# Two of six bias additions of an attention unit move from VectorE to GpSimd, with the second batch's sum behind the first low part

## What was changed

The bias addition of the two scores tiles that were transposed (additions 2 and 5 of a unit) is taken from VectorE, where it was four instructions a tile that also gave the maxima. GpSimd now adds the bias to a whole tile in one instruction, and VectorE takes the four maxima in one reduction. The first batch's sum stands behind the low part of V in GpSimd's order; the second batch's stands in the next unit behind the low part of that unit's first chunk. SyncE, no longer GpSimd, issues the loads of the third and fourth chunk of the next group's q, k and v weights. ScalarE's order changes in the second unit and at the tail, and VectorE's at the tail.

```diff
 # SyncE
+            def last_qkv(g, c):
+                sp.wait_ge(raw_split, g * (2 * NC) + c - 1)
...
+                sp.dma_start(raw[:, c % 2, 0:HPG * D], rows[:, bass.ds(g * (HPG * D), HPG * D)]).then_inc(last_loaded[c % 2], 16)
+                sp.dma_start(raw[:, c % 2, HPG * D:QKV_W].rearrange("p (a n) -> p a n", a=2), kv).then_inc(last_loaded[c % 2], 16)
+            def last_of_group(g):
+                v = g * QUADS + QUADS - 1
+                turn_v(v)
+                scores_out(v, 0)
+                last_qkv(g + 1, 2)
+                scores_in(v, 0)
+                last_qkv(g + 1, 3)
+                turn_rest(v)
+                turn_second(v)
 # GpSimd
                 for c in range(NC):
                     if c == 2:
                         v_lo_part(g * QUADS - 1)
+                        sum_scores(g * QUADS - 1, 0)
...
                     split(raw[:, c % 2, :], wqkv_hi[:, c, :], wqkv_lo[:, c, :], g * (2 * NC) + SETUP + c + 1)
-                    if c < 2:
-                        load_after(g, c)
+            def sum_scores(u, b):
+                pool.wait_ge(s_in[b], u * 16 + 16)
+                pool.wait_ge(bias_ready, group_count(u))
+                by_head = score_tile(b).rearrange("p (i h c) -> p h i c", i=P // BLK, h=HPG)
+                pool.tensor_tensor(by_head, by_head, bias[:, :, P:SEQ].rearrange("p h (i c) -> p h i c", c=BLK),
+                                   ALU.add).then_inc(scores_summed, 1)
+            def pT_lo_first(u):
+                pT_lo_part(u, 0)
+                sum_scores(u - 1, 1)
+                pT_lo_part(u, 1)
+                pT_lo_part(u, 2)
             def plain_body(u):
-                for c in range(CHUNKS):
+                pT_lo_first(u)
+                for c in range(3, CHUNKS):
                     pT_lo_part(u, c)
                 v_lo_part(u)
+                sum_scores(u, 0)
 # in group(g, last), between the splits of w_o
                     pT_lo_part(u + 1, h)
+                    if h == 0:
+                        sum_scores(u, 1)
...
 # ScalarE
-                    exps(u - 1, 3)
...
+                    if is_second(u):
+                        pT_hi_part(u, 0)
+                    exps(u - 1, 3)
                     exps(u - 1, 4)
-                    pT_hi_part(u, 0)
+                    if not is_second(u):
+                        pT_hi_part(u, 0)
...
 # ScalarE, at the tail
             pT_hi_part(u, 0)
+            pT_hi_part(u, 1)
             normalise(u - 1, 2)
             exps(u - 1, 5)
-            pT_hi_part(u, 1)
+            pT_hi_part(u, 2)
             normalise(u - 1, 3)
             oT_hi_part(u, 0)
-            pT_hi_part(u, 2)
 # VectorE
+            def find_max(u, b):
+                dve.wait_ge(scores_summed, u * 2 + b + 1)
+                n = 4 * (2 * b + 1)
+                dve.tensor_reduce(negmax[:, n:n + HPG], score_tile(b).rearrange("p (i h c) -> p h i c", i=P // BLK, h=HPG),
+                                  AX_XY, ALU.max, negate=True).then_inc(scores_biased, 1)
 # in a unit's body
                     if attn and i == 0:
                         invert_sums(u - 1, 2)
-                        add_bias(u - 1, 5)
+                    if attn and i == 1:
+                        find_max(u - 1, 1)
...
-                add_bias(u, 2)
+                find_max(u, 0)
 # GpSimd at the tail, in the second quarter's additions of the dense bias
+                if j == 1:
+                    sum_scores(UNITS - 1, 1)
 # VectorE at the tail
-            add_bias(u - 1, 5)
             dense_part(1, 1, 0)
             invert_sums(u - 1, 2)
             dense_part(1, 1, 1)
+            find_max(u - 1, 1)
```

More of the change, by code:

```diff
@@ L12 @@
 AX_X = mybir.AxisListType.X
+AX_XY = mybir.AxisListType.XY
 P = 128
@@ L144, in build @@
         raw_loaded = [sem("raw_loaded0"), sem("raw_loaded1")]
+        last_loaded = [sem("last_loaded0"), sem("last_loaded1")]
         assign_loaded = sem("assign_loaded")
@@ L208, in build @@
         s_in = [sem("s_in0"), sem("s_in1")]
+        scores_summed = sem("scores_summed")
         scores_biased = sem("scores_biased")
@@ L449, in turn_first, with turn_rest @@
                 scores_in(v, 0)
+                turn_rest(v)
+            def turn_rest(v):
                 scores_out(v, 1)
@@ L465, in turn_second, with unit @@
                 turn_in(v, 5)
+            def last_qkv(g, c):
+                sp.wait_ge(raw_split, g * (2 * NC) + c - 1)
+                rows = w_qkv[c * P:(c + 1) * P, :]
+                kv = rows[:, NH * D:].rearrange("p (a n) -> p a n", a=2)[:, :, bass.ds(g * D, D)]
+                sp.dma_start(raw[:, c % 2, 0:HPG * D], rows[:, bass.ds(g * (HPG * D), HPG * D)]).then_inc(last_loaded[c % 2], 16)
+                sp.dma_start(raw[:, c % 2, HPG * D:QKV_W].rearrange("p (a n) -> p a n", a=2), kv).then_inc(last_loaded[c % 2], 16)
+            def unit(v):
+                turn_v(v)
+                turn_first(v)
+                turn_second(v)
+            def last_of_group(g):
+                v = g * QUADS + QUADS - 1
+                turn_v(v)
+                scores_out(v, 0)
+                last_qkv(g + 1, 2)
+                scores_in(v, 0)
+                last_qkv(g + 1, 3)
+                turn_rest(v)
+                turn_second(v)
             def turn_v(v):
@@ L499, in _ @@
             turn_second(0)
[L500 to L503, removed]
+            for v in range(1, QUADS - 1):
+                unit(v)
+            last_of_group(0)
+            with sp.Fori(1, NKV - 1) as g:
+                for q in range(QUADS - 1):
+                    unit(g * QUADS + q)
+                last_of_group(g)
+            unit(UNITS - QUADS)
+            turn_v(UNITS - 3)
+            scores_out(UNITS - 3, 0)
+            scores_in(UNITS - 3, 0)
             sp.wait_ge(qkv_mm, PROJ_OUTS * (UNITS - QUADS + 1))
@@ L510, in _ @@
             sp.dma_start(bias_bc[:], b_ffn.rearrange("(a n) -> a n", a=1).broadcast_to([P, HID])).then_inc(bias_loaded, 16)
[L511 to L514, removed]
+            turn_rest(UNITS - 3)
+            turn_second(UNITS - 3)
+            unit(UNITS - 2)
             turn_v(UNITS - 1)
@@ L564, in load_after @@
                 pool.wait_ge(raw_split, g * (2 * NC) + n + 1)
-                if n + 2 < NC:
-                    load_qkv(g, n + 2)
-                elif n + 2 < 2 * NC:
+                if n + 2 < 2 * NC:
                     load_o(g, n + 2 - NC)
@@ L575, in split_qkv @@
                         v_lo_part(g * QUADS - 1)
-                    pool.wait_ge(raw_loaded[c % 2], g * 96 - 96 + 32 * (c // 2 + 1))
+                        sum_scores(g * QUADS - 1, 0)
+                    if c < 2:
+                        pool.wait_ge(raw_loaded[c % 2], g * 64 - 32)
+                    else:
+                        pool.wait_ge(last_loaded[c % 2], g * 32)
                     split(raw[:, c % 2, :], wqkv_hi[:, c, :], wqkv_lo[:, c, :], g * (2 * NC) + SETUP + c + 1)
-                    if c < 2:
-                        load_after(g, c)
             def split_o(g, h):
@@ L585, in split_o @@
                 else:
-                    pool.wait_ge(raw_loaded[h % 2], g * 96 - 32 + 16 * (h // 2 + 1))
+                    pool.wait_ge(raw_loaded[h % 2], g * 64 - 32 + 16 * (h // 2 + 1))
                 split(raw[:, h % 2, 0:HID], wo_hi[:, h, :], wo_lo[:, h, :], g * (2 * NC) + SETUP + NC + h + 1)
@@ L603, in plain_body @@
             def plain_body(u):
-                for c in range(CHUNKS):
+                pT_lo_first(u)
+                for c in range(3, CHUNKS):
                     pT_lo_part(u, c)
                 v_lo_part(u)
+                sum_scores(u, 0)
             def group(g, last):
                 u = g * QUADS
-                for c in range(3):
-                    pT_lo_part(u, c)
+                pT_lo_first(u)
                 pool.wait_ge(scores_biased, g * (BIASED * QUADS))
@@ L635, in group @@
                 v_lo_part(u + 1)
+                sum_scores(u + 1, 0)
                 plain_body(u + 2)
                 if not last:
-                    for c in range(CHUNKS):
+                    pT_lo_first(u + 3)
+                    for c in range(3, CHUNKS):
                         pT_lo_part(u + 3, c)
@@ L667, in _ @@
                     v_lo_part(0)
+                if h == 3:
+                    sum_scores(0, 0)
                 split_o(0, h)
@@ L676, in _ @@
                 v_lo_part(u)
-            for c in range(CHUNKS):
+                sum_scores(u, 0)
+            pT_lo_first(QUADS - 1)
+            for c in range(3, CHUNKS):
                 pT_lo_part(QUADS - 1, c)
@@ L764, in exps @@
                 for _, n, s in head_slices(e):
-                    ins = act.activation(s, s, ACT.Exp, bias=negmax[:, n:n + 1], scale=-1.0, accum_out=rowsum[:, n:n + 1])
+                    ins = act.activation(s, s, ACT.Exp, bias=negmax[:, n:n + 1], scale=1.0 if e % 3 == 2 else -1.0,
```

(7 more changed lines are left out.)

## The computation

```python
x = x + attention(layernorm(x))     # x: 8 x 256 x 512; 32 heads, 8 KV heads, D = 128
#   q, k, v = split(h @ w_qkv)      # 512 x 6144
#   scores  = q @ k.T * D**-0.5 - slope[head] * sqrt(max(i - j, 0)), -inf where j > i
#   out     = softmax(scores) @ v @ w_o
x = x + ffn(layernorm(x))
#   dots  = softmax(h @ centroids.T / 0.1);  hits = dots > 0.01
#   dense = h @ weight.T + bias, kept where the row has a hit and the column's cluster is hit
```

## Baseline

| engine | busy us | share of the span |
|---|---|---|
| PE (TensorE matmul) | 1238.5 | 97% |
| DVE (VectorE) | 787.2 | 62% |
| ACT (ScalarE) | 751.9 | 59% |
| POOL (GpSimd) | 520.2 | 41% |

### Profiler output for the unedited kernel

One profiled execution on the slowest core, in us unless ns is written; L12 is line 12 of the kernel. 1 busy time (PEld: TensorE's weight loads), 2 busy tenths in 40 slices (PEclk: granted clock), 3 DMA queues, 4 the chain that ended last, 5 costly groups with the idle time before them and its releaser, 6 DMA issues.

```text
span 1270.7 us, 21113 instructions
## 1 busy us (share of the span) xinstructions
PE 1238.5 (97%) x5880; PEld 1029.3 (81%) x5880; DVE 787.2 (62%) x2086; ACT 751.9 (59%) x2171; POOL 520.2 (41%) x476
## 2 busy tenths in 40 slices
PE   9899999999999999999999999999999999999988
PEld 8688878887788878887888878888788878888777
DVE  7777656566555565656565566555655566668577
ACT  5776566565555656665556656664566566556443
POOL 4422636226342545226352455325452364233213
PEclk9899999999999999999999999999999999999999
DMA  5543535444453444444443444534444444523203
GB/s 199 178 132 123 161 119 182 140 135 142 152 173 123 141 160 154 157 140 132 165 155 118 161 160 149 166 124 149 142 155 149 138 160 154 168 83 116 92 9 133
DMA packets 205530, 180.71 MB, mean 142 GB/s; under 512 B 12096, under 2 KB 158784, under 8 KB 205504
## 3 DMA queue, kind: packets, MB, share of 16 engines
q1 hardware_dynamic: 199680, 162.04, 38.8%
q0 software_dynamic: 5824, 18.36, 4.9%
HBM read 101.45 MB, written 78.91 MB: 142 GB/s over the span
## 4 chain that ended last, share of the span: by engine, by line
issue 34%; PE 31%; POOL 21%; DVE 5%; ACT 4%; DMA 4%; POOLq 1%; SPq 0%; DVEq 0%; ACTq 0%
PE ps L1385 29%; POOL ring L592 11%; POOL wqkv_lo L551 2%; POOL wo_lo L551 2%; POOL v_lo L598 2%; POOL wqkv_hi L549 2%; ACT prob L765 1%; DMA vT<-turned_s 1%; PE ps L1405 1%; DMA turned<-ring_whole 1%; POOL wo_hi L549 1%; ACT prob L777 1%; POOL raw L557 1%; POOL raw L560 1%; DVE vT L1083 1%
## 5 line engine op out<-in xcount | busy, mean ns | idle before, releaser
L1385 PE MATMUL ps<-xnT,wqkv_hi 128*128 (+2 forms) x1560 | 483.3, 391 | 1.7 <-DVE kT L1005 1.3
L592 POOL TENSOR_TENSOR ring<-ring_whole,pT_hi 128x512 fp32r<-128x512 f32 x189 | 246.1, 1302 | 522.3 <-ACT pT_hi L756 522.0
L1385 PEld LDWEIGHTS ps<-xnT,wqkv_hi 128*128 128x128 f32 x1560 | 289.2, 188 | 67.4 <-DVE kT L1005 6.1
L1385 PE MATMUL ps<-xnT,wqkv_lo 128*128 (+1 forms) x780 | 303.3, 389 | 0.0
L765 ACT ACTIVATE prob<-prob,negmax 128x256 f32<-128x256 f32 (+1 forms) x384 | 177.1, 463 | 187.5 <-DVE negmax L1083 187.5
L1385 PE MATMUL ps<-wo_hi,oT_hi 128*128 128x512 f32 x512 | 200.1, 391 | 0.8 <-DVE acc L1062 0.8
L1385 PE MATMUL ps<-wo_lo,oT_hi 128*128 128x512 f32 x512 | 199.6, 390 | 0.0
L1385 PE MATMUL ps<-wo_hi,oT_lo 128*128 128x512 f32 x512 | 199.2, 389 | 0.0
L756 ACT ACTIVATE pT_hi<-ring_whole 128x512 fp32r<-128x512 f32 x189 | 118.0, 625 | 129.9 <-DMA ring_whole<-turned 88.3
L1062 DVE TENSOR_TENSOR acc<-ps,acc 128x512 f32 (+1 forms) x128 | 88.2, 690 | 146.6 <-PE ps L1385 146.2
L1385 PEld LDWEIGHTS ps<-xnT,wqkv_lo 128*128 128x128 f32 x780 | 146.9, 188 | 30.8
(11 more groups left out here) (155 smaller groups left out, 1788.4 us busy)
## 6 DMA issues: line engine op xcount, KB each, us to landing
turned<-ring_whole SPq DMA_DIRECT2D x189, 256.0 KB, 2.1
ring_whole<-turned SPq DMA_DIRECT2D x189, 256.0 KB, 2.9
turned_v<-vT SPq DMA_DIRECT2D x32, 256.0 KB, 2.0
turned_s<-prob SPq DMA_DIRECT2D x32, 256.0 KB, 2.0
prob<-turned_s SPq DMA_DIRECT2D x32, 256.0 KB, 2.7
turned_s<-vT SPq DMA_DIRECT2D x32, 256.0 KB, 2.0
vT<-turned_s SPq DMA_DIRECT2D x32, 256.0 KB, 3.8
vT<-turned_v SPq DMA_DIRECT2D x31, 256.0 KB, 2.7
```

Of the source, the lines that this page charges most:

```text
L592: pool.tensor_tensor(ring_slot(c), whole_slot(c), pT_hi[:, c % 2, :].bitcast(F32), ALU.subtract).then_inc(pT_lo_done, 1)
L1385: ins = pe.matmul(dst, l, r, start=start and m == 0, stop=stop and m == n - 1)
```

## Forecast, written ahead of the run

TensorE was taken to bound the kernel, with only its waits for low parts to win. The terms -2 (second unit), -9 (group ends) and +4 (sums on GpSimd) gave -7 us, so 1268 us, range 1261 to 1277.

## On the chip

The edit saved 1.8% of the run time.

The changed kernel takes 1252.53 us (median; 1251.31 to 1253.09), the one before 1275.35 us in the same comparison; the ratio is 0.9818, 95% interval 0.9801 to 0.9836. The profiled execution after took 1253.09 us.

A forecast was written before the change was run, and what follows sets the result against it.

The forecast's parts named there:

- TensorE bounds the kernel, and only its waits for low parts can be won, 15.8 us: Whole kernel: TensorE busy 1238.5 of 1270.7 us; winnable are its 15 waits for GpSimd's low parts of probabilities, 15.8 us.
- The 141 us put on those additions: VectorE: about 141 us of bias sums leave it, claimed worth almost nothing by itself.
- The stops are the echo of V's late low part: Group ends: DMA issues and waits between GpSimd's weight splits delay V's low part, so the next unit's first chunk waits.
- The group ends give 9 us: Group ends: SyncE issuing the loads brings GpSimd's work earlier, about 1.3 us a group, 9 us in seven.
- the stop at the sixth chunk, put at half a microsecond: First unit of each group: TensorE mostly waits again at the sixth chunk, about half a microsecond.
- The sum in a group's second unit costs 0.6 us, 4 us in all: A group's second unit: a 1.3 us GpSimd sum against 0.8 us slack costs 0.6 us, 4 us in seven groups.
- The second unit gives 2 us: Second unit, TensorE's 4.17 us wait: ScalarE makes the first high part ahead of four exponentials, estimated 2 us off.
- The sums may each make the next low part late in the first two units of a group, 1 us each, 1280 us: Counter-case: GpSimd's sums wait for transposed scores, delaying low parts; about 1280 us with nothing won; slower overall given 0.17.

## Afterwards

### Why the prediction was wrong in size and mechanism, and right in direction

**The main cause.** The kernel before lost its time at the seven group ends, where VectorE's two-input bias additions were blocked by GpSimd's weight splits: the four additions of the first batch took 3.9 us there and 0.89 us elsewhere. That delayed the exponentials, the first probability chunk and TensorE. The change cures it twice: SyncE issues the loads, so the splits are nearly over when VectorE comes; and the addition itself becomes a GpSimd sum and a one-input reduction that takes 0.64 us even beside a split. With the loads alone moved the kernel took 1254.8 us against 1274.7; with the sums and the new orders of ScalarE and VectorE but not the loads, 1263.6 us. In both, the stop of TensorE at the first chunk of each group's first unit was gone.

**Between the third unit and the last the sums added nothing to that.** Once the loads are moved, the additions of the first batch are hardly held any more: the four took 0.97 to 1.41 us. In this stretch the trace with the loads alone moved gained 20.1 us and the trace of the whole change 16.5 us, as the sums bring 5.1 us of new stops. That the whole change is still 2.3 us faster than the loads alone (1252.5 against 1254.8 us) comes, in the two traces, from behind the last unit: there the whole change gained 3.9 us and the loads alone lost 1.2.

**"TensorE bounds the kernel, and only its waits for low parts can be won, 15.8 us": right in kind, too small in size.** Time freed on VectorE is not what counted: with the loads alone moved, 19.9 us came with all of VectorE's additions in place. (The 141 us put on those additions also count rows that overlap; without overlap they cover 121 us, and the reductions bring 43 us back, so that VectorE lost 74.) But TensorE's listed waits are not the whole of what it loses, as the sum below shows.

**"The stops are the echo of V's late low part": wrong.** This step failed. With V's low part made nearly 5 us earlier and all else as it was, the kernel took 1274.1 us against 1274.7, and the stop at the first chunk stayed at 0.93 us. GpSimd was not late there: it had idled for 6.12 us, waiting for ScalarE's high part, before it made the first chunk's low part. What delayed ScalarE were the additions of the first batch, held by the splits. A hold of this kind stood in the timeline before, in the second batch's additions, where one took 1.38 us beside a low part and the others 0.29:

```profile
560.86 0.29 DVE L1083 CUSTOM_DVE_ANT_0 vT<-vT,bias 128x128 f32<-128x128 f32 x1
...
561.07 1.38 DVE L1083 CUSTOM_DVE_ANT_0 vT<-vT,bias 128x128 f32<-128x128 f32 x1
...
560.95 1.35 POOL L592 TENSOR_TENSOR ring<-ring_whole,pT_hi 128x512 fp32r<-128x512 f32 x1 [14.15 <-ACT pT_hi L756]
```

The load move was forecast to help, and did, but through the splits' place in time. That the direction came out right is partly luck: the same reasoning would have promised the 9 us to V's low part moved alone, which brought nothing.

**"The group ends give 9 us": too small.** The stops at the first and the sixth chunk behind the seven ends are listed with 9.5 us of idle time in the kernel before, about what was forecast. With the loads alone moved, the seven ends gave 17.8 us in the trace. Three things were left out of the sum. First, a stop costs more than its listed idle time. At the first chunk of a group's first unit the start-to-start time over the chunk was 2.29 us before (599.76 to 602.05) and 0.91 us after (594.15 to 595.06), so 1.4 us where the wait listed is 0.94; 9.3 us at the seven ends. A matmul counts as busy for 0.39 us while the next one can start 0.23 us behind it, and the first ones after a stop follow at 0.33 to 0.41 us. Second, the stop at the sixth chunk, put at half a microsecond, cost 0.8 us on average by the same measure, 5.4 us in all. Third, at six of the seven ends the next group's first projection waited for its last weight split: at 593.71, just behind the split's end at 593.57, it started 0.46 us behind its predecessor instead of 0.23; 1.8 us in all. Together these are 16.5 of the 17.8 us.

**"The sum in a group's second unit costs 0.6 us, 4 us in all": about right.** TensorE stops there after the change, 0.49 us as listed and 0.78 us by the starts in six groups and 0.43 us in the last, 5.1 us in all.

**"The second unit gives 2 us": wrong.** The high part made first took the stop from 4.17 to 1.57 us, but ScalarE's four exponentials then stood ahead of its high parts of q, and TensorE waited 3.27 us for VectorE's low part of q. The unit came out within 0.1 us of what it was; in both kernels the granted clock fell to 0.5 of full speed, 1.2 GHz, during the stops, and stayed there for 6.8 us (from 49.4 us before, from 52.4 us after).

**The stretch behind the last unit was not in the sum.** In the kernel before, VectorE had waited 2.86 us there for transposed scores, with two dense additions that TensorE needed stuck behind in its order:

```profile
1205.93 0.41 DVE L1083 CUSTOM_DVE_ANT_0 vT<-vT,bias 128x128 f32<-128x128 f32 x1 [2.86 <-DMA vT<-turned_s]
...
1208.83 0.50 PE L1385 MATMUL ps<-pT_hi,v_hi 128*128 128x512 f32 x1 [2.75 <-DVE selected L1149]
```

With them in front, TensorE's wait of 2.75 us went, one of 2.12 us for a low part of the probabilities became one of 1.67 us, and 3.9 us came back in the two traces compared. The new order alone measured 1268.3 us against 1274.7; why that is more than the traces show stays open.

**"The sums may each make the next low part late in the first two units of a group, 1 us each, 1280 us": only the stop in the second unit came, which the sum above had already.** In the first units of the groups and in plain units no such stop is seen. The price did not come out either: 1 us in each of 14 units is 14 us, which with nothing won gives 1289 us.

### What to carry to other kernels

Before a wait is explained by who came last, compare the length of the same instruction in a stretch where it is alone: 3.9 against 0.89 us led to the cause here, and neither the busy shares nor the wait list shows it. Then follow the chain from there to TensorE, for not every hold costs: with the loads alone moved, one or more of the second batch's additions were held in all 32 units (the four took 2.0 to 3.6 us), and the 20 us came all the same. When VectorE and GpSimd must work at the same time, give VectorE forms with one SBUF input, or move GpSimd's block in time; either one was enough to remove the stop at a group's first chunk. Choose the one that costs less elsewhere: the sums on GpSimd brought new stops, the earlier loads did not. Price a stop of TensorE by the start-to-start time over it, not by its listed idle time.

### What was not expected of the hardware

The hold is a matter of whole instructions: the held additions ended 0.13 to 0.16 us after GpSimd's instruction did, and with V's low part made one split earlier the additions began 0.4 us earlier against the splits' end, and only took 0.4 us longer (4.35 instead of 3.93 us). A reduction with one input in SBUF, in the same place, took 0.64 us.

TensorE's granted clock also fell to half for 3.4 us behind the last unit, in the kernel before from 1209.9 us on, after a stop of 2.75 us; in the changed kernel it stayed at full there. From the windows view of the kernel before and then of the one after (busy us and count of PE, PEld, DVE, ACT, POOL; granted clock, DMA share, GB/s):

```profile
1209.90:1213.30 3.40, 3.40 (x10) 2.63 (x9) 1.84 (x4) 3.22 (x13) 1.27 (x1) 0.50 0.00 0
```

```profile
1191.70:1195.10 3.40, 2.92 (x13) 2.07 (x12) 1.29 (x2) 2.80 (x12) 3.32 (x4) 1.00 0.28 78
```

Half the clock for 3.4 us loses an estimated 1.7 us by these rows, which is part of what the stretch behind the last unit gave.
